# Attention: three small VectorE events move from steps 8, 9, 11 to 8, 10, 12, and change places with the column maximum

## The diff under test

The VectorE part of "max0" and "max1" comes behind the column maximum of its step, that of "guard" stays ahead of it. "max1" moves from step 9 to step 10 (its VectorE part from step 10 to 11) and "guard" from step 11 to 12 (its VectorE part from 12 to 13). The other events ("out", "heads", "proj" of steps 2, 4 and 6) are also taken behind the column maximum. ScalarE sends the guard rows ahead of the exponential of step 13; before, it sent them behind that of step 12.

```diff
             if not (last and ul == 3):
-                ev[8], ev[9], ev[11] = "max0", "max1", "guard"
+                ev[8], ev[10], ev[12] = "max0", "max1", "guard"
             return ev
...
                     par = (k + EARLY) // 4 % 2
+                    ul, jb = divmod(st, NB)
+                    if jb == 13 and not (last and ul == 3):
+                        guards(events_before(it, ul, 12, first, last) + 1, (ul + 1) % 4)
                     exp_tile(it * (4 * NB) + st, st, first)
-                    ul, jb = divmod(st, NB)
-                    if jb == 12 and not (last and ul == 3):
-                        guards(events_before(it, ul, 11, first, last) + 1, (ul + 1) % 4)
...
-                    if jb > 0:
-                        take(unit_events(ul, first, last), jb - 1, it, ul, first, last)
+                    events = unit_events(ul, first, last)
+                    if events.get(jb - 1) == "guard":
+                        take(events, jb - 1, it, ul, first, last)
                     if not (last and st + LEAD >= 4 * NB):
                         al, ja = divmod(st + LEAD, NB)
                         a_max(b + LEAD, st, al, ja)
+                    if jb > 0 and events.get(jb - 1) != "guard":
+                        take(events, jb - 1, it, ul, first, last)
```

## The computation

```python
q, k, v = heads(x @ Wq.T + bq), heads(x @ Wk.T + bk), heads(x @ Wv.T + bv)   # [1, 16, 2048, 8]
attn_scores = jnp.einsum('bihd,bjhd->bhij', q, k) / scale
relation_probs = jax.nn.softmax(li[:, :, None, :] + lj[:, None, :, :] + rel_b, axis=-1)
bias = jnp.einsum('bijk,hk->bhij', relation_probs, logical_bias)
attn_scores = attn_scores + gate * bias
attn_weights = jax.nn.softmax(attn_scores, axis=-1)
out = jnp.einsum('bhij,bjhd->bihd', attn_weights, v)
x = x + out.reshape(b, s, d) @ Wo.T + bo
```

## Baseline

| | |
|---|---|
| median of 3 runs | 3338.99 us (3334.17 to 3342.46) |
| the profiled execution: its own time, its span | 3332.73 us, 3330.9 us |
| PE (TensorE matmul) busy | 3012.5 us, 90% of the span |
| PEld (TensorE weight load) busy | 2294.2 us, 69% |
| DVE (VectorE) busy | 2510.2 us, 75% |
| ACT (ScalarE) busy | 2033.4 us, 61% |
| POOL (GpSimd) busy | 2283.5 us, 69% |
| granted TensorE clock, mean | 0.96 of full speed |

### One profiled run, no edit

The page is one execution under the profiler, slowest core; times in us unless marked ns, Lnnn a source line. Parts: engine busy times, 40 slices in busy tenths (PEclk is TensorE's granted clock), DMA queues, the critical chain, the costliest instruction groups (busy, mean ns, idle before and its releaser), DMA issues.

```text
span 3330.9 us, 122555 instructions
## 1 busy us (share of the span) xinstructions
PE 3012.5 (90%) x53463; PEld 2294.2 (69%) x53463; DVE 2510.2 (75%) x3495; ACT 2033.4 (61%) x2669; POOL 2283.5 (69%) x1528
## 2 busy tenths in 40 slices
PE   3389988998989899996799999999999999999998
PEld 2267766776767667774477777777777777777776
DVE  4877777777787777762777877877877877877875
ACT  2245544555555455543577777777777777777775
POOL 1634444444444444412999999999999999999995
PEclk7699999999999899997999999999999999999999
DMA  5644434444444344422322223223222322322221
GB/s 117 109 69 82 82 69 76 82 82 76 79 79 76 71 78 79 82 42 77 99 65 60 68 65 94 68 63 96 68 65 69 93 65 60 102 64 61 73 73 46
DMA packets 253990, 251.90 MB, mean 76 GB/s; under 512 B 81999, under 2 KB 198624, under 8 KB 253328
## 3 DMA queue, kind: packets, MB, share of 16 engines
q1 hardware_dynamic: 251776, 243.67, 34.7%
q10 hardware_dynamic: 1680, 0.40, 0.1%
HBM read 96.22 MB, written 40.37 MB: 41 GB/s over the span
## 4 chain that ended last, share of the span: by engine, by line
PE 38%; ACT 8%; issue 4%; DVE 1%; POOL 1%; ACTq 0%; DVEq 0%; POOLq 0%
PE R L1232 11%; PE R L1239 9%; PE R L1342 5%; PE R L1256 5%; PE R L1330 4%; ACT kT L1361 3%; ACT sq L1373 3%; ACT kT L1366 2%; PE psB L1311 2%; PE R L1252 1%; PE psA L1305 0%; DVE ssq L1535 0%; DVE k L1501 0%; POOL kn L1443 0%; DVE mx L1510 0%
## 5 line engine op out<-in xcount | busy, mean ns | idle before, releaser
L660 ACT ACTIVATE prob<-psS 128x1024 f32<-128x1024 f32 x512 | 524.2, 1024 | 678.0 <-PE psS L537 675.5
L824 DVE TENSOR_TENSOR colmax<-psS,colmax 128x1024 f32<-128x1024 f32 x480 | 587.2, 1223 | 286.2 <-PE psS L537 282.5
L537 PE MATMUL psS<-diag,pst 128*128 128x64 bf16 x16384 | 599.0, 196 | 17.3 <-issue 17.2
L1232 PE MATMUL R<-wqkv,xsT 128*128 128x512 f32 x1152 | 573.1, 620 | 36.8 <-ACT sq L1373 31.4
L537 PEld LDWEIGHTS psS<-diag,pst 128*128 128x128 f16 x16384 | 531.6, 100 | 80.2 <-issue 28.8
L529 PE MATMUL psS<-qst,kst 48*128 48x128 bf16 (+1 forms) x8192 | 387.1, 223 | 186.3 <-DMA pst<-p_parts 88.6
L758 POOL TENSOR_TENSOR rel<-rel,rec 128x1024 f32<-128x1024 f32 x64 | 151.9, 2373 | 503.1 <-DVE rec L837 503.1
L529 PEld LDWEIGHTS psS<-qst,kst 48*128 48x128 bf16 (+1 forms) x8192 | 240.9, 96 | 340.5 <-issue 166.0
L1361 ACT ACTIVATE kT<-R 64x1024 f32<-64x1024 f32 x192 | 195.7, 1019 | 423.9 <-PE R L1239 422.7
L1232 PEld LDWEIGHTS R<-wqkv,xsT 128*128 128x128 f32 x1152 | 196.8, 190 | 227.3 <-issue 159.6
L571 PE MATMUL psO<-prob,v 128*9 128x128 f32 x8192 | 333.7, 280 | 11.5 <-issue 10.8
(11 more groups left out here) (190 smaller groups left out, 6140.6 us busy)
## 6 DMA issues: line engine op xcount, KB each, us to landing
v<-vs SPq DMA_DIRECT2D x576, 128.0 KB, 2.4
pst<-p_parts SPq DMA_DIRECT2D x512, 128.0 KB, 5.0
p_parts<-stage SPq DMA_DIRECT2D x64, 512.0 KB, 3.1
v<-vs SPq DMA_DIRECT2D x384, 64.0 KB, 2.0
wqkv<-in_L_ffn_Wqkv SPq DMA_DIRECT2D x18, 512.0 KB
q_stack<-qpart SPq DMA_DIRECT2D x6, 512.0 KB
qst<-q_stack SPq DMA_DIRECT2D x32, 96.0 KB, 3.5
wo<-in_L_ffn_Wo SPq DMA_DIRECT2D x6, 512.0 KB
```

The source lines that it names most:

```text
L537: last = pe.matmul(o, pst[:, par, g, P * jb:P * (jb + 1)], diag[:, par, g, h0:h0 + HH // 2, :], start=False, stop=(g == NG - 1), skip_grou ...
L660: act.activation(prob[:, st % 2, :], psS[:, slot_of("b", st)].rearrange("p a b -> p (a b)"), ACT.Exp)\
L824: dve.tensor_tensor(dst, src, dst, ALU.max).then_inc(a_read, 1)
L1232: last = pe.matmul(R[slot[kind, n]][:, c, :], xsT[:, n % 3, :], w[:, INNER * which + 512 * c:INNER * which + 512 * (c + 1)], start=True, s ...
```

## On the chip

Run time went down by 2.6%.

The changed kernel takes 3250.81 us (median, 3238.49 to 3259.23) against 3337.77 us for the kernel before: a ratio of 0.9736, 95% interval 0.9701 to 0.9770, some 87 us faster. The profiled execution took 3259.23 us, its span is 3257.4 us.

A forecast was written before the change was run, and what follows sets the result against it. TensorE was taken to set the attention's pace, except once a unit, when it waits for VectorE. From 3337.77 us, 59 us of waits and some 10 us of slower matmuls were to go: 3272 us, 8 times in 10 between 3235 and 3315.

The forecast's parts named there:

- The maximum goes first, so that TensorE has its PSUM place back in time: Attention, once a unit: step 11's column maximum goes ahead of VectorE's chain, saving about 1.9 us in 31 units, 59 us.
- GpSimd's operation should mostly be over by then: At the moved chain: without the stretched operation, step 12's maximum is delayed by only 0.8 us, not 2.4 us.
- The path to the other side: Chain meets GpSimd again, delays step 12's maximum 2.4 us, holds up guard's transpose: 1 us a unit more, 3370 us; slower 0.04.
- The wait: TensorE waiting for VectorE's column maximum in attention: 2.8 us a unit, 87 us in 31 units; 0.8 to 1.0 stays.
- TensorE's slower matmuls behind each wait: Attention: matmuls run slower behind each long TensorE wait; removing the waits may give some 10 us more.

## Afterwards

### Why the prediction held, and which of its reasons did not

The prediction was 3272 us (3235 to 3315), faster with a chance of 0.88; measured were 3250.81 us, a ratio of 0.9736 (0.9701 to 0.9770).

**The main cause.** In 28 of the 31 units VectorE's chain of small operations on 8 columns, which follows the second set of maximum transposes, ran beside a GpSimd operation, and one of its members, in seven units two, was held until that operation ended: mostly 1.83 us instead of 0.17. The column maximum behind it came late, and TensorE stood until the maximum had read the PSUM place in which the next score tile goes, 80.7 us over the attention. The change moves the chain into a gap between two GpSimd operations; no member is stretched in any of the 31 units, and 15.4 us of waiting is left. That the collision is the cost, and not the order of chain and maximum, is shown from four sides: in two units near the end of the kernel before, where no GpSimd operation ran beside the chain, TensorE stood for only 0.59 and 0.67 us; with order and steps of the kernel before, and GpSimd's operation only held back until the chain was through, the kernel took 3262.09 us (ratio 0.9752, 0.9708 to 0.9796); with the new order alone, where the chain met another GpSimd operation, 3347.3 us (1.0004, 0.9978 to 1.0029); with the whole change and one more GpSimd operation in the gap, 3355.65 us (1.0033, 1.0013 to 1.0054).

**The maximum goes first, so that TensorE has its PSUM place back in time.** This was the prediction's first reason. It is true of that place, and it was worth nothing by itself. With the order alone the wait for the place fell to 15.7 us, but TensorE then waited 48.4 us for the chain's end at the guard transposes, and 21.2 us at the second set of maximum transposes for the reduction that had moved behind the maximum. The chain's length came back one wait further on.

**GpSimd's operation should mostly be over by then.** This stood in the prediction as a side condition, so that the chain would hold the next maximum back by 0.8 us and not by 2.4; it carried the whole sum. Of the combinations that ran, it holds only for order and steps together: with the new steps alone (3340.21 us, 0.999, 0.9964 to 1.0016) a cast of 8 columns started 0.03 us behind a GpSimd operation of 2.13 us and took 2.13 us; with the new order alone another member took 1.99 us beside the same operation. Both moves together bring the chain's first member to that operation's end (703.85 beside 704.00 us in one unit), and its last to about the start of the next. The prediction named the GpSimd operation that met the chain before, and not the one behind it, which decides here; no row that it cited shows the gap. That the chain would fall into this gap was worked out nowhere; it was luck, and the time with it.

**The path to the other side**, the chain meeting GpSimd again and holding up the guard's transposes, was named with 3370 us. It was real: the changed kernel with the extra GpSimd operation went that way, with 77.8 us of waiting at the guard transposes and 3355.65 us, and with the new order alone it was taken in part, with 3347.3 us.

**The sizes.** The wait was put at 2.8 us a unit, 87 us in all, of which 0.8 to 1.0 us a unit was to stay: a saving of 59 us. It was 80.7 us, 2.6 us a unit, of which 15.4 / 31 = 0.5 us stayed: a saving of 65.3 us. TensorE's slower matmuls behind each wait were put at 10 us; its busy time fell by 22.9 us with the same matmuls. In the kernel before the granted clock was 1.00 of full speed in a quiet stretch and 0.61, a mix of 2.4 and 1.2 GHz, right behind the 2.51 us wait (two stretches, from 717.2 and from 734.4 us):

```profile
717.20:724.70 7.50, 7.50 (x211) 5.97 (x206) 6.71 (x8) 3.07 (x3) 4.49 (x3) 1.00 0.80 127
734.40:738.60 4.20, 4.07 (x74) 2.93 (x74) 1.57 (x3) 2.17 (x3) 0.94 (x1) 0.61 0.37 125
```

The clock is the third number from the end of a line. From 300 to 1300 us it rose from 0.96 to 0.99. Wait and busy time together are 65.3 + 22.9 = 88.2 us less, of which some 14 us came back as "issue" waits of the score matmuls (17.2 to 26.4 us, and 7.5 to 12.2 us), which leaves some 74 us; the prediction had 69 and no such return. The profiled spans differ by 73.5 us, the medians by 87: the profiled execution before (3332.73 us) was faster than each of its timed runs, the one after (3259.23 us) the slowest of its four.

Not settled: whether the order and the spread are worth anything once the collision is gone. The changed kernel and the old one with GpSimd held differ by less than their intervals (ratios 0.9736 and 0.9752), and their attentions, first to last exponential, take 1283.5 and 1282.7 us. Sending the guard rows ahead of the exponential was not tried alone.

### What to carry to other kernels

When a small VectorE operation takes ten times its usual time, look at what GpSimd runs at that moment: the lost time counts as *busy* time of VectorE and shows in no wait of VectorE, only in that of the engine behind it. Compare the minimum and the median duration of one line over all its executions; here a tenfold spread with the same shape (171 and 1824 ns) was the sign. Before reordering around a slow chain, try one wait that holds the other engine's operation off: here it brought as much as the whole change, and it doesn't depend on the chain falling into a gap, which one operation of 1.30 us closed again.

### What the runs showed of the hardware

VectorE's scaling, its plain casts and its operations with two SBUF inputs, all on 8 columns, were held until the GpSimd operation beside them, started earlier, had ended: mostly 1.1 to 2.1 us instead of 0.17, with an end 0.02 to 0.04 us behind GpSimd's. Not every operation that reads only SBUF was held: the chain's last cast, to 24 columns in another order, took 0.18 us in the 28 units of the changed kernel in which it ran beside a GpSimd addition (L750), and the reciprocals of 128 columns took 0.94 us with GpSimd busy or idle. Those that read PSUM were not held: the column maximum took 1.21 to 1.23 us and the reduction of the transposed maxima 0.63 to 0.69 us with GpSimd busy or idle. The Trainium skill, "SBUF — State Buffer", section "Who interferes with whom", says that VectorE and GpSimd share one pair of SBUF ports as an exclusive lock, taken by VectorE's copies, casts and tensor-with-scalar operations in their two-port modes and, against GpSimd's reads, by operations with two SBUF inputs, and that whoever starts first holds it. The traces agree with the lock: with the new steps alone, the cast that took 2.13 us beside a GpSimd operation of 2.13 us had started 0.03 us behind it. In which mode an operation ran, no trace here shows.

Not expected: a chain of dependent operations is caught again and again. With one more GpSimd operation in the gap, each of three GpSimd operations in a row caught one member (1.23, 1.18 and 1.11 us), which had started 0.10, 0.10 and 0.19 us behind it.
